# Layer 2's causal mask: added by VectorE in the row-maximum instruction instead of by a mask matmul on TensorE

### What is the reference?

```python
def _attention(h, wq, bq, wk, bk, wv, bv, wo, bo):       # layer 2; H, HD = 16, 128
    ...
    q = q * cos + _rotate_half(q) * sin
    k = k * cos + _rotate_half(k) * sin
    scores = jnp.einsum('bhqd,bhkd->bhqk', q, k) / math.sqrt(HD)
    causal = jnp.tril(jnp.ones((s, s), bool))
    scores = jnp.where(causal[None, None], scores, jnp.finfo(jnp.float32).min)
    probs = jax.nn.softmax(scores.astype(jnp.float32), axis=-1).astype(q.dtype)
    out = jnp.einsum('bhqk,bhkd->bhqd', probs, v)
    out = out.transpose(0, 2, 1, 3).reshape(b, s, H * HD)
    return out @ wo + bo
```

### What does the change do?

In layer 2 the mask matmul is gone. VectorE clears one column of a new tile, and then for each half of the queries one instruction adds the mask to the scores, multiplies by -1, writes the result into the tile of probabilities in SBUF, and takes the minimum of what it wrote as the negated row maximum. ScalarE's exponential reads those values from SBUF, with a scale of -1, in place of the scores in PSUM. The scores of a later head wait for the row maximum of the head that had the bank, not for its exponential (the first two heads of a unit still wait for the exponentials of the unit before). The mask in SBUF is now 128 columns of zeros, set once, and the triangle.

```diff
@@ scalar: exp_head
                 for t in range(NT):
                     n = T if layer == 0 or t else P
-                    last = act.activation(probs[:, h, t, 0:n], ps_s[h % 2][:, t * T:t * T + n], ACT.Exp,
+                    src = ps_s[h % 2][:, t * T:t * T + n] if layer == 0 else probs[:, h, t, 0:n]
+                    last = act.activation(probs[:, h, t, 0:n], src, ACT.Exp, scale=1.0 if layer == 0 else -1.0,
                                           bias=neg_max[:, h, t:t + 1], accum_out=row_sum[:, h, t:t + 1])
@@ vector: row_max
-                    dve.tensor_reduce(neg_max[:, h, 0:1], ps_s[h % 2][:, 0:P], axis=X, op=ALU.max, negate=True)
-                    last = dve.tensor_reduce(neg_max[:, h, 1:2], ps_s[h % 2][:, T:2 * T], axis=X, op=ALU.max, negate=True)
+                    dve.memset(s_seen[:, h:h + 1], 0.0)
+                    for t in range(NT):
+                        n = T if t else P
+                        last = dve.tensor_tensor_reduce(probs[:, h, t, 0:n], ps_s[h % 2][:, t * T:t * T + n], mask_sb[:, T - n:T],
+                                                        scale=-1.0, scalar=3.0e38, op0=ALU.add, op1=ALU.min,
+                                                        accum_out=neg_max[:, h, t:t + 1])
                 last.then_inc(max_done, 1)
@@ vector: start
+            dve.memset(mask_sb[:, 0:P], 0.0)
@@ tensor: scores
+                bank_read = exp_done if layer == 0 else max_done
                 if h >= 2:
-                    pe.wait_ge(exp_done, 4 * U + h - 1)
+                    pe.wait_ge(bank_read, 4 * U + h - 1)
                 else:
                     pe.wait_ge(exp_done, 4 * U)
@@
-                if layer == 1:
-
-                    diagonals = ps_s[h % 2][:].rearrange("p (a k) -> p a k", k=P)[:, 0:4:3]
-                    last = pe.matmul(diagonals, mask_sb[:, 0], mask_sb[:, 1].unsqueeze(1).to_broadcast([P, NT, P]),
-                                     start=False, stop=True, skip_group_check=True)
                 last.then_inc(s_done, 1)
```

More of the change, by code:

```diff
@@ L29 @@
 F32 = mybir.dt.float32
+BF16 = mybir.dt.bfloat16
 F32R = mybir.dt.float32r
-BF16 = mybir.dt.bfloat16
 ALU = mybir.AluOpType
@@ L101, in build @@
         pause = sb("pause", [1])
+        s_seen = sb("s_seen", [GH])
         ident_sb = sb("ident_sb", [P])
-        mask_sb = sb("mask_sb", [2, P], BF16)
+        mask_sb = sb("mask_sb", [T], BF16)
         rope_sb = sb("rope_sb", [2, NT, D])
@@ L276, in _ @@
             sp.dma_start(first_x[2], x_d[2]).then_inc(res_in, 16)
-            for dst, src in ((qk_scale_sb[:], qk_scale), (mask_sb[:], masks), (rope_sb[:], rope), (bv_sb[:], bv),
+            for dst, src in ((qk_scale_sb[:], qk_scale), (mask_sb[:, P:T], masks[:, 1]), (rope_sb[:], rope), (bv_sb[:], bv),
                              (bo_sb[:], bo.partition_broadcast(P)), (ln_sb[:, 0], ln1), (ln_sb[:, 1], ln2),
```

### What does the profiler show before the change?

One profiled execution on the slowest core, in us unless ns is written; L12 is line 12 of the kernel. 1 busy time (PEld: TensorE's weight loads), 2 busy tenths in 40 slices (PEclk: granted clock), 3 DMA queues, 4 the chain that ended last, 5 costly groups with the idle time before them and its releaser, 6 DMA issues.

```text
span 1532.8 us, 32317 instructions
## 1 busy us (share of the span) xinstructions
PE 1464.1 (96%) x9184; PEld 1281.3 (84%) x9184; DVE 1261.6 (82%) x2878; ACT 867.4 (57%) x2329; POOL 593.7 (39%) x634
## 2 busy tenths in 40 slices
PE   5999999999999999998899999999999999999886
PEld 4888888888888887887788888888888888888775
DVE  6787667766677669999888889998888899998788
ACT  4665666656666556655454555555555455546864
POOL 3333333233333235555533333333333335443454
PEclk8999999999999999999999999999999999999999
DMA  4112211111111121222111121112111211110011
GB/s 138 63 64 74 69 59 57 55 68 68 49 67 55 68 89 64 87 68 75 63 55 68 68 82 68 62 54 82 69 55 68 82 69 69 49 55 27 2 35 62
DMA packets 57584, 98.99 MB, mean 65 GB/s; under 512 B 6736, under 2 KB 13264, under 8 KB 57552
## 3 DMA queue, kind: packets, MB, share of 16 engines
q1 hardware_dynamic: 57408, 98.55, 18.5%
q10 hardware_dynamic: 144, 0.07, 0.0%
HBM read 28.33 MB, written 4.19 MB: 21 GB/s over the span
## 4 chain that ended last, share of the span: by engine, by line
PE 75%; DVE 12%; issue 6%; ACT 4%; POOL 2%; DMA 1%; ACTq 0%; DVEq 0%; SPq 0%; POOLq 0%
PE ps_proj L1538 29%; PE ps_y L1617 10%; PE ps_s L1572 10%; PE ps_tr L1555 7%; PE ps_o L1604 6%; PE ps_tr L1591 5%; PE ps_o L1606 5%; DVE qk L959 1%; DVE rot_b L951 1%; DVE probs L977 1%; DVE scratch L941 1%; PE ps_s L1578 1%; ACT rot_b L841 1%; DMA y<-in_weights 1%; DVE neg_max L964 1%
## 5 line engine op out<-in xcount | busy, mean ns | idle before, releaser
L413 POOL TENSOR_TENSOR rot_a<-scratch,rope_sb 128x512 f32<-128x512 f32 x128 | 184.1, 1440 | 248.7 <-DVE scratch L941 127.1
L601 ACT ACTIVATE probs<-ps_s,neg_max 128x256 f32<-128x256 f32 (+1 forms) x512 | 224.4, 449 | 52.4 <-DVE neg_max L968 34.4
L1538 PE MATMUL ps_proj<-w_high,xq_high 128*128 (+1 forms) x504 | 217.3, 431 | 0.0
L1538 PE MATMUL ps_proj<-w_high,xq_low 128*128 (+1 forms) x504 | 199.4, 396 | 0.0
L1538 PE MATMUL ps_proj<-w_low,xq_high 128*128 (+1 forms) x504 | 197.8, 393 | 0.0
L977 DVE TENSOR_SCALAR probs<-probs,inv_sum 128x256 f32<-128x256 f32 (+1 forms) x512 | 173.9, 382 | 9.1
L402 POOL TENSOR_TENSOR meansq<-sumsq,eps_sum 128x4 f32<-128x4 f32 x128 | 28.0, 218 | 382.7 <-DVE sumsq L922 382.7
L1617 PE MATMUL ps_y<-w_high,oT_high 128*128 (+1 forms) x512 | 158.1, 309 | 10.3 <-DVE oT_low L989 8.1
L1572 PE MATMUL ps_s<-qkT_high 128*128 128x256 f32 (+1 forms) x512 | 161.0, 315 | 5.6 <-ACT probs L601 2.9
L1604 PE MATMUL ps_o<-probsT,v 128*128 128x256 f32 x512 | 154.2, 383 | 1.0 <-ACT probsT L585 0.6
L1555 PE MATMUL ps_tr<-ident_sb,qk 128*128 128x128 f32 x1024 | 145.7, 276 | 7.0 <-DVE qk L1295 3.4
(11 more groups left out here) (188 smaller groups left out, 3982.1 us busy)
## 6 DMA issues: line engine op xcount, KB each, us to landing
w_stage<-in_weights SPq DMA_DIRECT2D x64, 256.0 KB, 2.6
xq_high<-xT_high SPq DMA_DIRECT2D x63, 256.0 KB, 2.3
xq_low<-xT_low SPq DMA_DIRECT2D x63, 256.0 KB, 2.4
xv_high<-xT_high SPq DMA_DIRECT2D x63, 256.0 KB, 2.3
xv_low<-xT_low SPq DMA_DIRECT2D x63, 256.0 KB, 2.4
res<-in_x SPq DMA_DIRECT2D x14, 256.0 KB, 2.8
bias_sb<-in_bias_qk SPq DMA_DIRECT2D x4, 512.0 KB, 3.6
x_dram<-res SPq DMA_DIRECT2D x8, 256.0 KB, 2.0
```

Of the source, the lines that this page charges most:

```text
L413: pool.tensor_tensor(rot_a[:, i % 2].rearrange("p (h d) -> p h d", h=GH), scratch[:, i % 2].rearrange("p (h d) -> p h d", h=GH), cos, ALU. ...
L601: last = act.activation(probs[:, h, t, 0:n], ps_s[h % 2][:, t * T:t * T + n], ACT.Exp, bias=neg_max[:, h, t:t + 1], accum_out=row_sum[:, h ...
L1538: last = pe.matmul(dst[:], src[a][:, c, t * P:(t + 1) * P], w_cols(base, 2 * m + c, 0, GW, w), start=(n == 0), stop=(n == 5))
```

### What were the times without the change?

| | |
|---|---|
| time, median of 3 runs | 1533.69 us (1533.12 to 1533.77) |
| span of the profiled execution | 1532.8 us |
| TensorE busy, whole span | 1464.1 us (96%) |
| VectorE busy, whole span | 1261.6 us (82%) |
| ScalarE busy, whole span | 867.4 us (57%) |
| GpSimd busy, whole span | 593.7 us (39%) |
| 980 to 1200 us (middle of layer 2): TensorE / VectorE / ScalarE / GpSimd busy of 220 us | 220.00 / 196.08 / 113.91 / 80.29 us |
| granted TensorE clock from 980 to 1200 us | 1.00 of full speed |
| chain of waits that ended last, by engine | TensorE 75%, VectorE 12%, issue 6%, ScalarE 4% |

### What was expected?

VectorE was to replace TensorE as the bound: about 1.0 us of new work less 0.6 us of slack lengthens a unit by about 0.4 us, 32 units by 13 us, giving 1546 us, range 1524 to 1567 us.

### What happened to the run time?

The edit hardly moved the run time (-0.34%).

| | before | after |
|---|---|---|
| time, median of 8 runs each | 1533.73 us (1531.84 to 1534.80) | 1528.43 us (1526.42 to 1530.05) |
| ratio, 95% interval | | 0.9966 [0.9956, 0.9976] |
| span of the profiled execution | 1532.8 us | 1525.9 us |
| mean middle unit of layer 2 | 20.16 us | 20.03 us |

The change makes the kernel faster by 0.34%, about 5 us. The forecast was 1546 us, slower.

A forecast was written before the change was run, and what follows sets the result against it.

The forecast's parts named there:

- TensorE sets the pace only narrowly: Mid layer 2, before the change: TensorE busy for all of 220 us, VectorE for 196.
- 15 us of removed matmuls: TensorE, layer 2: 0.12 us a mask matmul, four heads in 32 units, 15 us at most, only where TensorE stays the bound.
- the size of the new work on VectorE: VectorE, each head: a memset and perhaps two accumulator reads add 0.15 to 0.4 us, 0.25 likeliest; about 1.0 us a unit.
- where the slack was read: VectorE, unit's end: last rotated q and k written at 933.64 us, their transposes run from 934.33, 0.7 us slack at most.
- VectorE's row maxima stood on the chain of waits: Layer 2, before the change: VectorE's two reductions of a head step by 0.20 and 0.33 us on the chain.
- The way to the other side: New instructions cost at most 0.15 us a head, slack covers them, TensorE stays bound: down to 1519 us; faster: chance 0.26.
- ScalarE's reading from SBUF: ScalarE, layer 2: busy for 114 of 220 us, so it was said not to matter.
- the earlier release of the score banks: Score banks, layer 2: releasing them earlier was said to help little when VectorE is late; no size given.

### Why was the prediction wrong?

The change took 0.34% off, 1533.73 to 1528.43 us, where the forecast was 0.8% slower. That 1528.43 us lies inside the stated range, 1524 to 1567 us, is luck of a wide range; the direction was wrong. The cause of the measured outcome: taking the mask matmul off frees 0.5 us of TensorE in a unit, but another path through the unit was only about 0.1 us shorter than TensorE's. It runs from the load of a block of weights over GpSimd, which splits them and then rotates, to VectorE, whose division of the probabilities of head 0 ends only when that rotation has ended (0.34 to 0.36 us after it in each of the 23 middle intervals), and on to the division of head 3 and its transposes on TensorE. So a middle unit of layer 2, one in which nothing but attention and the next unit's projections is done, goes from 20.16 to 20.03 us. It would be 19.68, which it takes where TensorE alone sets the pace. TensorE now waits for the divided probabilities, 12.6 us in the middle units where it was 0.8 before. With the matmul left out and nothing put in its place the kernel took 1528.64 us, the same.

- That TensorE sets the pace only narrowly was right, and so was that it would not stay the only bound. It is why 15 us of removed matmuls gave 5. But the bound that came was there already and did not come from the new work.
- The step that failed first was the size of the new work on VectorE: 0.25 us a head was forecast, from a memset and two accumulator reads, with ScalarE's 205 ns for a read as the bound. Measured are 0.03 us: the reads take 84 ns and the memset 59, but they run under the instruction beside them, and a head goes from 0.53 to 0.56 us. The sum was to be 1.0 us a unit; it is 0.12. With the whole change and a matmul of zeros in the old place the kernel took 1532.69 us, the same as before, so this work alone costs nothing that can be measured while TensorE sets the pace.
- The step that failed second was where the slack was read. The prediction took the time between the last rotated q and k and the transposes that need them, 0.6 to 0.7 us; it is real and was still there after. But another hand-over, a point where one engine waits for what another has made, binds: the transposes of the last heads' probabilities. Its slack was about 0.1 us, as the kernel without the matmul shows: 20.13 us is TensorE's time of a unit, 20.04 us what the other path allowed. With the new work priced right, this step alone would have left TensorE the bound and made the forecast too fast, at 1519 us.
- That VectorE's row maxima stood on the chain of waits before the change was read from one interval, the longest of the middle units with 21.10 us, in which weights landed 3.8 us after they were asked for in place of 2.6. In the other 22 the chain has TensorE alone.
- The way to the other side was named, with a chance of 0.26 for a faster kernel: new instructions under 0.15 us a head and TensorE still the bound. Its first half came true, its second did not.
- What fills VectorE's branch was not looked at: 0.4 to 0.5 us of it is one division held up beside GpSimd's rotation. With GpSimd's rotation moved ahead of its split of the weights, and the low part of that split behind the third rotation, the kernel took 1519.63 us with the change, and only 1530.07 us without it. Of the order and the change, either alone gives 3 to 5 us, and both together 13 to 14.
- ScalarE's reading from SBUF did not matter, as forecast: the kernel with the matmul of zeros has it too. Nor did the earlier release of the score banks: with the late release put back the kernel took 1528.76 us.

Open is how much of the 5 us lies outside the middle units, which give 3.0 us, and the last seven units, which give 0.4: ahead of them kernels with the same instructions differ by 1 to 2 us.

### What carries over to other kernels?

Work taken from the busiest engine is worth only the distance to the next branch, and that distance has to be read at each hand-over between the engines and in a typical unit, not at the one hand-over that closes the unit, not in the one unit that stands out, and not from busy shares. The cheapest test is to leave the work out with nothing in its place: if that brings no more than the change, look for what lengthens the other branch. Here it was a collision with a third engine: taking it away gave 9 us more with the matmul gone, and 3 us with the matmul in place. A chain of waits does not name such a collision; an instruction that takes 1.04 us in one place and 0.55 us in another does. An order that removes one collision can make another, so two good moves have to be run together before they are added up.

### What did the runs show of the hardware?

- A VectorE instruction that adds two tensors and keeps a running minimum took 420 ns for 128x256 and 287 ns for 128x128 from PSUM and SBUF, where the plain reduction from PSUM alone took 413 and 282 ns. The result's read is an instruction of its own, 84 ns, that starts with the next one. The Trainium skill, in VectorE: DVE Perf Modes, section Two Vector instructions with no wait between them, says that an instruction with an accumulator output is two instructions; the trace agrees, with two reads of 84 ns for each head.
- VectorE's division within SBUF went from 0.55 us for a pair to 1.04 us beside GpSimd's rotation and to 0.93 us beside its weight split. In the chain of waits it goes on at 916.47 us, when GpSimd's rotation ends. Two of VectorE's rotations took 2.89 us beside GpSimd and 1.82 us with less of it beside them. The Trainium skill, in SBUF — State Buffer, section Who interferes with whom, says that a VectorE instruction in a mode that uses two ports contends with GpSimd, and that whoever issues first gets the shared pair of SBUF ports for the whole instruction; the division's row agrees, with 0.49 us more and an end right behind GpSimd's rotation. Which mode the division ran in, no row shows.
